# Gate pass of a graph network: VectorE's half of the second subtraction moved between its two softplus additions

## What was changed

In VectorE's tick the second softplus addition (L2045), which writes `log_s` and raises `soft_s`, and VectorE's half of the second subtraction (L2051), which writes `piece2` and raises `piece2_v`, change places. Both keep their own waits.

```diff
                             at_least(dve, s["sig"], n - 1)
                             dve.scalar_tensor_tensor(out=soft_f, in0=half(z[h % 2], 0), scalar=0.0, in1=log_f,
                                                      op0=ALU.max, op1=ALU.add).then_inc(s["soft_f"], 1)
-                            dve.wait_ge(s["log_s"], n)
-                            dve.scalar_tensor_tensor(out=log_s, in0=half(z[h % 2], 1), scalar=0.0, in1=log_s,
-                                                     op0=ALU.max, op1=ALU.add).then_inc(s["soft_s"], 1)
                         if p := part(5):
                             h, st, n, nth = p
                             dve.wait_ge(s["rest"], n)
                             at_least(dve, s["acc_ps"], n - 2)
                             dve.tensor_tensor(piece2[h % 2][:, 0:LOW, :], rest[h % 2][:, 0:LOW, :], top(rest[h % 2])[:, 0:LOW, :],
                                               ALU.subtract).then_inc(s["piece2_v"], 1)
+                        if p := part(4):
+                            h, st, n, nth = p
+                            dve.wait_ge(s["log_s"], n)
+                            dve.scalar_tensor_tensor(out=log_s, in0=half(z[h % 2], 1), scalar=0.0, in1=log_s,
+                                                     op0=ALU.max, op1=ALU.add).then_inc(s["soft_s"], 1)
                         if p := part(2):
                             h, st, n, nth = p
                             dve.wait_ge(far_ready[h % WA], 32 * ring(h, nth))
                             at_least(dve, s["soft_s"], n - 2)
```

## What the kernel has to compute

```python
x_i = node_attrs[source]
x_j = node_attrs[target]
z = jnp.concatenate([x_i, x_j, edge_attrs], axis=-1)
h = jax.nn.sigmoid(z @ W_f + b_f) * jax.nn.softplus(z @ W_s + b_s)
message = jax.ops.segment_sum(h, source, num_segments=node_attrs.shape[0])
```

## The kernel as it stood

| what | value |
|---|---|
| time, median of 3 runs | 10,625.29 us (10,618.07 to 10,628.9) |
| profiled execution | 10,627.72 us, span 10,626.0 us |
| gate pass, first to last start of L2042 | 7706.8 to 8639.3 us |
| from 7706 to 8646 us (940 us), busy | VectorE 872 us, GpSimd 833 us, ScalarE 832 us, TensorE 766 us |
| the same stretch | granted TensorE clock 0.99, DMA share 0.89, 266 GB/s |

### Its profile

The page is one execution under the profiler, slowest core; times in us unless marked ns, Lnnn a source line. Parts: engine busy times, 40 slices in busy tenths (PEclk is TensorE's granted clock), DMA queues, the critical chain, the costliest instruction groups (busy, mean ns, idle before and its releaser), DMA issues. The chain is left out here.

```text
span 10626.0 us, 359588 instructions
## 1 busy us (share of the span) xinstructions
PE 8057.8 (76%) x120661; PEld 7013.8 (66%) x120662; DVE 6667.4 (63%) x15383; ACT 5681.3 (53%) x15112; POOL 7006.0 (66%) x9327
## 2 busy tenths in 40 slices
PE   6666666646589999889998899996788856445666
PEld 5444444434488999789997799986666646445565
DVE  7444444456537888447775377764399983654686
ACT  2555555546528999448885388863288852001000
POOL 2777777777646777457775477751088956774786
PEclk8555555555599999899998999988999988558767
DMA  6222222269997677585554955567999959667887
GB/s 244 66 70 66 70 65 70 66 216 330 259 370 223 210 211 209 186 313 179 180 180 129 358 181 179 180 115 306 381 278 267 274 185 329 196 191 259 286 260 202
DMA packets 1309914, 2215.86 MB, mean 209 GB/s; under 512 B 301035, under 2 KB 756988, under 8 KB 1282814
## 3 DMA queue, kind: packets, MB, share of 16 engines
q1 hardware_dynamic: 979550, 1174.10, 35.5%
q0 software_dynamic: 217824, 515.78, 17.1%
q10 hardware_dynamic: 112320, 523.03, 12.3%
HBM read 1321.38 MB, written 845.82 MB: 204 GB/s over the span
## 5 line engine op out<-in xcount | busy, mean ns | idle before, releaser
L638 POOL DMA_INDIRECT by_src<-sort_rec,slots x1560 | 1542.4, 989 | 650.8 <-issue 650.2
L1298 POOL DMA_INDIRECT NEAR<-spread_f,gather_ids_l x1368 | 1346.3, 984 | 810.2 <-DVE z_l L1371 492.9
L1420 ACT ACTIVATE z_l<-z_l,sizes_l 128x64 f32<-128x64 f32 x5472 | 1372.2, 336 | 0.0
L1470 PE MATMUL bank<-m_l,hot_wide_l 128*128 128x64 f32 x10944 | 1354.5, 277 | 3.5 <-DVE m_l L1389 3.4
L1470 PEld LDWEIGHTS bank<-m_l,hot_wide_l 128*128 128x128 f32 x10944 | 1276.9, 192 | 5.1 <-issue 3.7
L772 PE MATMUL bank<-hots_t 104*128 104x512 bf16 (+3 forms) x1568 | 610.3, 465 | 727.6 <-ACT junk L597 727.2
L1305 POOL CAST hot_wide_l<-NEAR 128x512 f32<-128x512 bf16 x1368 | 886.8, 649 | 64.4 <-issue 61.7
L772 PEld LDWEIGHTS bank<-hots_t 104*128 104x128 bf16 x1568 | 217.6, 139 | 1025.0 <-ACT junk L597 839.1
L1488 PE MATMUL bank<-wm_diag,zr_t_l 128*128 128x128 f32 x5472 | 794.5, 288 | 0.0
L1488 PEld LDWEIGHTS bank<-wm_diag,zr_t_l 128*128 128x128 f32 x5472 | 664.0, 191 | 155.6 <-issue 155.6
L1182 POOL COPY unit_near_a<-NEARB 128x192 bf16 x1368 | 417.4, 351 | 426.9 <-PE bank_bf L1167 226.9
(11 more groups left out here) (378 smaller groups left out, 24102.2 us busy)
## 6 DMA issues: line engine op xcount, KB each, us to landing
spread_f<-unit_rows_a ACTq DMA_DIRECT2D x342, 512.0 KB, 5.9
hot_t_l<-dst_hots_t SPq DMA_DIRECT2D x456, 256.0 KB
NEAR<-dst_hots SPq DMA_DIRECT2D x456, 256.0 KB
unit_hot_a<-src_hots_t SPq DMA_DIRECT2D x342, 256.0 KB, 4.1
dst_hots<-NEAR SPq DMA_DIRECT2D x228, 256.0 KB, 3.5
dst_hots_t<-hot_t_l SPq DMA_DIRECT2D x228, 256.0 KB, 2.2
NEAR<-dst_hots_t SPq DMA_DIRECT2D x114, 512.0 KB, 12.4
spread_f<-sum_unit_rows ACTq DMA_DIRECT2D x114, 512.0 KB, 6.0
```

The lines of the kernel that those rows point to most:

```text
L638: pool.indirect_dma_start(out=by_src, out_offset=bass.IndirectOffsetOnAxis(ap=slots[h][:, j:j + 1], axis=0), in_=rec[h][:, j, :], in_offse ...
L1298: pool.indirect_dma_start(out=far_in[h % WA][:, g * GT:(g + 1) * GT, :].rearrange("p j f -> p (j f)"), out_offset=None, in_=spread_f, in_o ...
L1420: last = act.activation(z[h % WA][:, t, :], z[h % WA][:, t, :], ACT.Relu, scale=sizes[h % WA][:, 2, 0, t:t + 1])
L1470: last = pe.matmul(BA[h % 2][:, g * D:(g + 1) * D], lhsT=hot_wide[h % 2][:, t, :], rhs=m[h % WA][:, t, :], start=j == 0, stop=j == GT - 1)
```

## On the chip

The kernel now needs 0.78% more time.

The changed kernel takes 10,706.15 us (median of 8 runs, 10,698.0 to 10,715.76) against 10,623.17 us for the kernel before (8 runs beside it, 10,614.35 to 10,633.22). That is 83 us more: the ratio is 1.0078, with a 95% interval of 1.0067 to 1.0089. The forecast was 10,660 us, with a range up to 10,690 us.

What follows compares the result with a forecast made beforehand. The prediction took VectorE to bound the gate pass. It summed 10,625 us, 30 us for z's wait and 7 us for the earlier subtraction to 10,662 us, and predicted 10,660 us, range 10,640 to 10,690 us.

Steps and rivals of the forecast that it cites:

- the direction and the place: Gate pass: VectorE bounds it and z waits for its new neighbour; slower by over 0.2% given chance 0.77.
- the size of this wait: VectorE's second softplus addition and z as neighbours: 0.69 + 0.03 - 0.59 = 0.13 us more a step, 30 us.
- The cost of the earlier subtraction: VectorE's second subtraction, 0.6 us earlier, waits for GpSimd's first: 0.02 to 0.05 us a step left, 5 to 11 us.
- GpSimd would move up behind the product: GpSimd's first subtraction uses idle time in a slower step to start right behind the product; VectorE's 0.4 us wait nearly goes.
- strongest rival: GpSimd and the loop's turns pace much of the pass; slower pair falls into idle time, about 10,630 us; within 0.2%: 0.20.

Runs made afterwards that it cites:

- soft_s_first: Changed order, with only the z addition's wait for the second softplus addition stated first of its three waits; 10,700.09 us against 10,622.56 us for the kernel before.
- soft_s_last: Changed order, with only the z addition's wait for the second softplus addition stated last of its three waits; 10,692.89 us against 10,629.11 us for the kernel before.

## Review

### Why the prediction was wrong

**The main cause.** The change takes away the one instruction that stood between the second softplus addition and the z additions (which add the gathered and the expanded rows), and the z additions wait for just that softplus addition, because they write over the z that it reads. VectorE has next to no slack in this pass (ScalarE waits for its product in 224 steps, GpSimd in 185), so what the pair loses is lost in the step. From start to start the pair takes 0.89 us, where the softplus addition and its follower took 0.60 us. With the changed order kept and z in four buffers, so that this wait is for a softplus addition two steps older, the kernel took 10,650.5 us instead of 10,706.2 us, and the excess over the kernel before fell from 83 to 28 us. With the two made neighbours by moving the subtraction behind z instead, the kernel was 59 us slower than before.

**Right: the direction and the place.** The prediction said that VectorE bounds the pass and that z would have to wait for its neighbour. In the changed kernel, which has 228 steps, GpSimd waits for VectorE's product 185 times and ScalarE 224 times.

**Wrong: the size of this wait.** The prediction priced it at 0.13 us a step, 30 us: 0.10 us of overlap lost, and 0.03 us from the end of one instruction to the start of the waiting one. It measured 0.29 us, 66 us. The lost overlap was right (0.69 - 0.60 us); the gap was 0.21 us, not 0.03 us. The 0.03 us came from the accumulator additions and the softplus addition behind them, where the trace has nothing between the two. In the changed kernel's loop it has a wait instruction of 21 ns between the softplus addition and z, and behind that a register instruction of 57 ns. With this wait stated last, and the register instruction ahead of the pair, the gap fell from 0.21 to 0.10 us and the pass from 1008.0 to 987.3 us. With it stated first, the 16 steps outside the loop have nothing between the two, and there the gap is 0.03 us, as the prediction had it. A better match stood in the trace of before: between the two accumulator additions (L2076), the second of which waits for the first, stands a register instruction of 65 ns, and the gap is 0.15 us:

```profile
8198.88 0.21 DVE L2076 TENSOR_TENSOR ACC<-ACC,bank 128x64 f32 x1
8199.24 0.22 DVE L2076 TENSOR_TENSOR ACC<-ACC,bank 128x64 f32 x1
...
L2076 DVEq FUSED_REGOPS  x1: 65/65/65, 8199.1 to 8199.1; - x1
```

A wait on the neighbour takes the pair from 0.60 to 0.72 us with nothing between the two, and to 0.89 us in the changed kernel's loop.

**The cost of the earlier subtraction: near the forecast beside the slower pair, far above it alone.** The prediction gave 5 to 11 us to VectorE's subtraction standing closer behind GpSimd's. In the changed kernel the pass grew by 75 us, and 66 us of them are the pair's, so 9 us are left for it, inside the forecast. The prediction rightly saw that GpSimd would move up behind the product in slower steps (from 0.50 us behind it to 0.08 us), which brings the start of the subtraction to 0.63 us after the first softplus addition in an ordinary step, where a follower that waits for nothing starts 0.60 or 0.61 us after it. The mean is 0.68 us. Five long waits for GpSimd of up to 1.8 us are in it (7.4 us in all; before, five with 6.3 us). And once in eight steps, behind the loop's turn (the jump back to its start), the subtraction finds its input ready and then takes about 0.91 us instead of 0.42 us, in 26 steps of 228, of which 25 stand right behind the turn, and the step behind it starts its subtraction 0.80 us after the softplus addition.

Alone, in the kernel with the changed order and four z buffers, the earlier subtraction cost 28 us (21 us in the pass), and it started 0.80 us after the first softplus addition in the mean. The prediction let GpSimd move up because it has idle time in a slower step. Here the steps are shorter and it has none: it waits for the product 25 times instead of 185, and its gathers take 1.027 us in the mean instead of 0.989 us before, which is 17 us over the pass.

**The two costs are not a plain sum of their terms.** The wait costs 66 us by the pair's distances, but only 55 us of time on top of the earlier subtraction: without it the steps are shorter, so VectorE's subtraction starts later behind GpSimd's (0.80 against 0.68 us after the softplus addition), 26 us over the pass. That the long subtractions nearly vanish (2 instead of 26) gives back 14 us of it. Against the forecast of 37 us the change cost 83 us: 36 us more by the wait, 2 us by the subtraction, and some 8 us that lie in small differences and outside the pass, and that nothing here explains.

**Not borne out: the way to a smaller loss.** The prediction named as its strongest rival that the slower pair would fall into idle time that GpSimd and the loop's turns leave, for about 10,630 us. The loop's turn costs VectorE its 0.59 us of idle time in both kernels, and the waiting is paid in addition.

### What to carry to other kernels

On an engine with as little slack as VectorE here, an instruction between a producer and a waiter on the same engine hides a real cost (0.29 us a step here): before moving it away, look for waits on buffers used again, which name the instruction now ahead, and count both the lost overlap (0.09 us here) and the gap (0.03 to 0.26 us here). The gap differed with what the trace has between the two (DVEq rows), so it is to be read from a pair with the same instructions between: none, a wait instruction alone, or one with a register instruction behind it. If such neighbours can't be avoided, more buffers take the wait away (the pair was back at 0.60 us here), and stating the binding wait last takes away part of it (0.10 us a step here).

### What the runs showed of the hardware

- One and the same wait of a VectorE instruction on its neighbour cost different idle times, by nothing but the place of the wait among the others, and the trace has different instructions between the two:

| between the softplus addition and z | gap, us | where |
|---|---|---|
| nothing | 0.03 | soft_s_first, 16 steps outside the loop |
| a wait instruction, begun ahead of the softplus addition | 0.08 to 0.09 | changed kernel, the same 16 steps |
| a wait instruction of 21 ns | 0.10 | soft_s_last, 208 steps |
| a wait instruction of 50 ns | 0.13 | soft_s_last, outside the loop |
| a register instruction | 0.14 | soft_s_first, 130 steps |
| a wait instruction of 21 ns, a register instruction | 0.21 | changed kernel, 208 steps |
| two register instructions | 0.23 to 0.26 | soft_s_first, 78 steps |

- VectorE's subtraction of 128x256 elements took 0.42 us in most steps and 0.91 us in 26 of 228 in the changed kernel (0.78 to 0.93 us in 20 steps before, in 2 with four z buffers). In the changed kernel's timelines, here behind a loop's turn:

```profile
8225.37 0.91 DVE L2048 TENSOR_TENSOR gate_piece<-gate_rest 128x256 bf16<-128x256 f32 x1
```

and in an ordinary step of GpSimd and behind the turn:

```profile
8207.82 1.15 POOL L1955 DMA_INDIRECT gate_far_in<-spread_g,gate_ids  x1
...
8225.03 0.97 POOL L1955 DMA_INDIRECT gate_far_in<-spread_g,gate_ids  x1
```

In the ordinary step the subtraction starts first (8207.71), takes 0.42 us, and the gather that starts during it takes 1.15 us. Behind the turn the gather starts first (8225.03), takes 0.97 us, and the subtraction that starts during it ends at 8226.28, 0.28 us after the gather. But a gather that starts first does not always slow the subtraction. Two steps of the kernel before:

```profile
8160.37 0.97 POOL L1955 DMA_INDIRECT gate_far_in<-spread_g,gate_ids  x1 [0.16 <-issue]
8160.54 0.42 DVE L2051 TENSOR_TENSOR gate_piece<-gate_rest 128x256 bf16<-128x256 f32 x1
...
8133.13 0.99 POOL L1955 DMA_INDIRECT gate_far_in<-spread_g,gate_ids  x1 [0.16 <-POOL gate_ids L1952]
8133.46 0.92 DVE L2051 TENSOR_TENSOR gate_piece<-gate_rest 128x256 bf16<-128x256 f32 x1
```

There the subtraction took 0.42 us in all 63 steps in which it started 0.12 to 0.22 us behind a gather, and 0.78 to 0.93 us in all 19 in which it started 0.32 to 0.47 us behind one. So in these 82 steps the long subtraction goes with the later start behind the gather, and not only with which is first. No run changed only this, and the cause is not shown.
